# Three input buffers, input scaled in place, and scatters issued ahead of gathers in a two-layer selective-scan kernel

## What was changed

There are three x buffers in place of two, and x is loaded for the pair after next when the output of the pair before the present one has been stored. GpSimd multiplies x itself by the factor, in place, two pairs ahead; the scaled weights and their semaphores go, and TensorE reads the plain weights `inw`. ScalarE's last pass over x divides the factor out again (`PRM_S` for `PRM_A`). In GpSimd's list a cycle now is: scale x of pair i+2, scatter all of pair i+1, gather both heads of pair i. It waits for the completion of its scatters once a pair (before: every 4), and of its gathers once a head (before: every 4). The addition of the bias to the rows moves from VectorE to GpSimd, the first tap of the convolution from VectorE to ScalarE, and the block weights of a head are split off in VectorE's list. The order of all lists changes with it. The loads of C use 8 DMAs a pair, before 16. The loops over pairs are unrolled, and the scratch for the descriptors of dynamic DMAs is set to 4096 bytes. The constants that only the prologue needs are kept in another buffer, and `xf` is doubled.

```diff
-        xb = [sb("xb0", NB * CT * N), sb("xb1", NB * CT * N)]
-        wsc = sb("wsc", NB * CT * 2 * C)
+        xb = [sb(f"xb{par}", NB * CT * N) for par in range(XB)]
...
+            def cycle(i):                                  # SyncE
+                if 0 < i < PH - 2:
+                    for b in range(NB):
+                        sp.wait_ge(out_stored[(i - 1) % XB][b], 16 * ((i - 1) // XB + 1))
+                        load_x(i + 2, (i + 2) % XB, b)
                 for h in range(H):
+                    store_y(i, h)
+                if i < PH - 1:
                     store_c(i + 1)
                     load_rows(i + 1)
+                    load_c(i + 1)
+                for b in range(NB):
+                    store_out(i, b)
...
+            def scale_x(i):                                # GpSimd
+                hold(pcur_ready, i + 1)
+                par = i % XB
                 for b in range(NB):
+                    hold(x_in[par][b], x_loads(i))
+                    for ct in range(CT):
+                        last = nc.gpsimd.tensor_scalar(x_view(par, b, ct), x_view(par, b, ct),
+                                                       v(pcur, (par * NB + b) * PRM_W + PRM_P + ct, (1, 1)), 0.0, ALU.mult, ALU.add)
+                    last.then_inc(x_scaled, 1)
 
             def scatter(i, tiles):
                 for nt in tiles:
 
+                    hold(x_drained, i * X_U + NT + nt + 1)
+                    d = v(stage, nt * H * ROW + NB * P, (ROW, H), (NB, K1), (1, NB))
+                    nc.gpsimd.tensor_tensor(d, d, v(small, DBCB, (K1, H), (1, K1), (0, NB)), ALU.add).then_inc(stage_ready, 1)
                     hold(stage_ready, i * NT + nt + 1)
...
-                    if nt % 2:
+                    if nt == NT - 1:
 
                         hold(rows_scattered, 256 * i + 32 * (nt + 1))
...
-                    if nt % 4 == 3:
-
-                        hold(y_gathered[h], 128 * i + 16 * (nt + 1))
+                hold(y_gathered[h], 128 * (i + 1))
+
+            def cycle(i):
+                if i < PH - 2:
+                    scale_x(i + 2)
+                if i < PH - 1:
+                    scatter(i + 1, range(NT))
+                for h in range(H):
+                    gather(i, h)
...
-            def cycle(i, par, half):                       # TensorE
+            def cycle(i):
...
                 pe.wait_ge(r_ready, i * 2 + 2)
                 segments(i, 0)
+                if more:
+                    project(i + 1, 1, last)
+                    last = four(a_drained, (i + 2) * A_U)
+                chunk_sums(i, 0, 0)
+                segments(i, 1)
+                if more:
+                    rows(i + 1, 0, before_t)
+                    before_t = (x_drained, (i + 1) * X_U + NT)
+                chunk_sums(i, 0, 1)
                 for k in range(AHEAD):
                     turn(i, 0, k, before_t)
+                before_t = (t_drained, i * T_U + AHEAD)
+                if i:
+                    gate(i, par, range(0, 2), last)
                 if more:
+                    rows(i + 1, 1, before_t)
+                    before_t = (x_drained, (i + 2) * X_U)
...
+                results(i, 0, before_t, last, AHEAD, lambda: chunk_sums(i, 1, 0))
...
+                results(i, 1, (t_drained, i * T_U + 8), last, 0, lambda: None)
...
+                residual(i, par, range(0, 6), last)
+                turn_back(i, 0, (t_drained, (i + 1) * T_U), (0,))
+                residual(i, par, range(6, 7), last)
+                turn_back(i, 0, None, (1,))
+                residual(i, par, range(7, 8), last)
+                last = four(e_drained, (i + 1) * E_U)
+                if i < PH - 2:
+                    project(i + 2, 0, last)
+                    last = four(a_drained, (i + 2) * A_U + 4)
+                turn_back(i, 1, None)
+                output(i, last)
...
-    nc = _bacc.Bacc("TRN2", target_bir_lowering=False, num_devices=1)
+    nc = _bacc.Bacc("TRN2", target_bir_lowering=False, num_devices=1, dynamic_dma_scratch_size=4096)
```

More of the change, by code:

```diff
@@ L44 @@
 EEW = TOT + Q * CPT
-CONST_WIDTHS = dict(ident=P, after=P, upto=P, ones=P, group=P, before=P, notbefore=P,
-                    fromstart=L, chunk=CPT, causal=P, diag=L, gridcol=2 * NT)
+CONST_WIDTHS = dict(ident=P, after=P, upto=P, ones=P, fromstart=L, chunk=CPT, causal=P, diag=L, gridcol=2 * NT,
+                    group=P, before=P, notbefore=P)
+SETUP_ONLY = ("group", "before", "notbefore")
 CONST_AT = {}
@@ L53 @@
     _at += _width
-CONST_W = _at
-PRM_P, PRM_A, PRM_B, PRM_BIAS, PRM_W = 0, 2, 4, 6, 12
+SETUP_W = sum(CONST_WIDTHS[_name] for _name in SETUP_ONLY)
+CONST_W = _at - SETUP_W
+PRM_P, PRM_S, PRM_B, PRM_BIAS, PRM_W = 0, 2, 4, 6, 12
 def constants():
@@ L97, in build @@
         CH = 4
+        XB = 3
         cst = sb("cst", CONST_W)
@@ L149, in build @@
         c_stored = sem("c_stored")
-        crow_in = [sem(f"crow_in{h}") for h in range(H)]
+        crow_in = sem("crow_in")
         y_stored = [sem(f"y_stored{h}") for h in range(H)]
@@ L216, in last_phase, with ends_next, x_loads @@
             return isinstance(i, int) and i == PH - 1
+        def ends_next(i):
+            return isinstance(i, int) and i >= PH - 2
         def residual_at(i):
             return stage if last_phase(i) else rs
[L222 to L228, removed]
+        LOADS = [(k + XB) % PH for k in range(PH)]
+        seen = [0] * XB
+        PARKED = []
+        for k in range(PH):
+            par = (k + XB - (PH - XB) % XB) % XB
+            seen[par] += 1
+            PARKED.append((LOADS[k], par, seen[par]))
+        def x_loads(i):
+            return 16 * (seen[i % XB] + i // XB)
         def x_view(par, b, ct, off=0, n=N):
@@ L259, in _ @@
             sp.dma_start(v(small, OUTB, (1, 2)), outb_d).then_inc(weights_in, 16)
-            for b in range(NB):
-                load_x(1, 1, b)
+            load_for_statistics(1)
             sp.dma_start(v(inw, 0, (3 * C, CT), (1, 3 * C)), inw_d).then_inc(weights_in, 16)
@@ L269, in _ @@
             sp.dma_start(v(xp, 664, (1, C), parts=E), b2_d).then_inc(weights_in, 16)
[L270 to L276, removed]
+            for k in range(2, PH):
+                load_for_statistics(k)
             def store_c(i):
@@ L293, in load_rows, with load_c @@
                                  bass.AP(xt_d, off, [[ROW, P], [P * ROW, H * NT], [1, width]])).then_inc(loaded, 16)
-            def load_c(i, turned):
+            def load_c(i):
                 sp.wait_ge(c_stored, 16 * (i + 1))
-                wait(sp, y_full, turned)
+                if not first(i):
+                    sp.wait_ge(y_full, i * Y_U)
                 run = L * S * NB
[L300 to L303, removed]
@@ L305, in store_out, with store_y @@
-            def store_out(i, par, b):
+                for c in range(CPT):
+                    sp.dma_start(v(crow, 0, (run, H * NT), (1, run), parts=L, p0=c * L),
+                                 bass.AP(cd_d, c * run, [[0, L], [CPT * run, H * NT], [1, run]])).then_inc(crow_in, 16)
+            def store_y(i, h):
+                sp.wait_ge(r_drained, i * R_U + (h + 1) * 4)
+                sp.dma_start(bass.AP(yt_d, h * N * NB * P, [[NB * P, P], [P * NB * P, NT], [1, NB * P]]),
+                             v(rs, h * NT * NB * P, (NB * P, NT), (1, NB * P))).then_inc(y_stored[h], 16)
@@ L330, in _ @@
+                for b in range(NB):
+                    store_out(i, b)
             store_c(0)
             load_rows(0)
[L332 to L339, removed]
+            load_c(0)
+            for i in range(PH):
+                cycle(i)
@@ L340, in _ @@
+            for i in range(PH - XB, PH):
                 for b in range(NB):
-                    sp.wait_ge(out_stored[par][b], 16 * (PH // 2))
+                    sp.wait_ge(out_stored[i % XB][b], 16 * (i // XB + 1))
         @block.gpsimd
@@ L406, in gather @@
                         in_offset=bass.IndirectOffsetOnAxis(ap=idx[:, k:k + 1], axis=0)).then_inc(y_gathered[h], 16)
-                    if nt % 4 == 3:
-                        hold(y_gathered[h], 128 * i + 16 * (nt + 1))
-            def cycle(i, par, half):
[L412 to L434, removed]
+                hold(y_gathered[h], 128 * (i + 1))
[6 more added lines that the diff above has]
+                    gather(i, h)
+            scale_x(0)
+            scale_x(1)
             hold(ranks_ready, 1)
             scatter(0, range(NT))
-            hold(pcur_ready, 2)
-            weights_x(1, 1, 0)
-            phases(pool, cycle)
+            for i in range(PH):
+                cycle(i)
         @block.scalar
@@ L614, in output @@
                                              bias=v(small, OUTB + ot, (1, 1))).then_inc(o_drained, 1)
-            def cycle(i, par, half):
-                more = not last_phase(i)
+            def cycle(i):
+                par, nxt = i % XB, (i + 1) % XB
+                more = i < PH - 1
                 decays(i, 0)
```

(151 more changed lines are left out.)

225 lines of the change are left out of this document (84 added, 141 removed).

## What the kernel has to compute

```python
# layer 0
g = gn(x)                                   # group norm
s0 = sigmoid(mixture of small experts of mean(g))     # one scale per image and channel
x = x + g * s0
# layer 1
xz = silu(in_proj_w @ gn(x) + in_proj_b)    # 768 channels
x_ssm, res, gate = split(xz, 3)
xf = silu(depthwise_conv3(x_ssm) + dw_b)    # along the tokens
dbc = dbc_w @ xf + dbc_b                    # per head: dt, B_t (8), C_t (8)
x_h, dt, B_t, C_t = all gathered along the tokens by perm[head]
y_h = selective_scan(x_h, softplus(dt), -exp(A_log), B_t, C_t, D)
y = y_h gathered by the inverse of perm
y = y * silu(gate) + res
x = x + silu(out_proj_w @ y + out_proj_b)
```

## Where the time went without the edit

| what | value |
| --- | --- |
| median of 3 runs | 1135.19 us |
| profiled execution: its time, its span | 1131.97 us, 1130.1 us |
| TensorE busy | 841.9 us (74%) |
| VectorE busy | 619.5 us (55%) |
| ScalarE busy | 548.2 us (49%) |
| GpSimd busy | 381.1 us (34%) |
| granted TensorE clock, mean | 0.875 |
| HBM traffic | 142.62 MB, mean 126 GB/s |

### Profiler output for the unedited kernel

How to read it: one execution, slowest core, us unless ns; L and a number is a source line. 1 busy time by engine, 2 the same in 40 slices (tenths; PEclk the granted TensorE clock), 3 DMA queues, 4 the chain that set the end, 5 groups by cost and what they waited for, 6 DMA issues and landing times.

```text
span 1130.1 us, 12852 instructions
## 1 busy us (share of the span) xinstructions
PE 841.9 (74%) x3988; PEld 539.9 (48%) x3988; DVE 619.5 (55%) x1184; ACT 548.2 (49%) x1055; POOL 381.1 (34%) x356
## 2 busy tenths in 40 slices
PE   2029835977799868966897869986897789887846
PEld 0025515743476435732584346743574348544533
DVE  5966217832785249533882278443873378326623
ACT  4824423534655446543554464454553475545531
POOL 0001330353425513552435432552345342550140
PEclk9558775988899889988999989898998899998978
DMA  9830172234913293227623391328432581329122
GB/s 342 324 146 1 52 159 36 76 107 124 241 54 99 82 223 127 97 70 184 161 66 109 105 254 60 99 69 204 132 111 81 150 205 60 107 74 232 47 89 88
DMA packets 112061, 142.62 MB, mean 126 GB/s; under 512 B 41705, under 2 KB 91122, under 8 KB 111986
## 3 DMA queue, kind: packets, MB, share of 16 engines
q1 hardware_dynamic: 99698, 105.91, 34.3%
q0 software_dynamic: 12288, 35.80, 9.7%
HBM read 89.12 MB, written 53.61 MB: 126 GB/s over the span
## 4 chain that ended last, share of the span: by engine, by line
PE 27%; DMA 24%; issue 15%; POOL 12%; DVE 10%; SPq 7%; ACT 4%; POOLq 0%; another core or an unknown queue 0%; DVEq 0%; ACTq 0%
PE pj L1173 11%; DMA xb<-in_x 9%; DMA xt_scratch<-stage,idx 7%; POOL crow L404 6%; DMA crow<-yt_scratch,idx 6%; POOL xt_scratch L390 5%; SPq L302 4%; PE pj L1241 3%; PE st L1220 3%; PE tp L1196 2%; ACT big L523 2%; PE pj L1251 2%; DMA yt_scratch<-rs 2%; PE tp L1194 2%; DVE rs L747 1%
## 5 line engine op out<-in xcount | busy, mean ns | idle before, releaser
L1173 PE MATMUL pj<-xb,wsc 128*128 128x512 f32 x768 | 387.9, 650 | 44.5 <-DMA xb<-in_x 24.7
L1173 PEld LDWEIGHTS pj<-xb,wsc 128*128 128x128 f32 x768 | 153.5, 211 | 207.0 <-issue 198.7
L404 POOL DMA_INDIRECT crow<-yt_scratch,idx x128 | 147.0, 1149 | 285.5 <-DMA yt_scratch<-rs 187.8
L358 POOL TENSOR_SCALAR wsc<-inw,pcur 128x256 f32<-128x256 f32 x96 | 99.4, 1049 | 321.7 <-PE pj L1173 214.9
L390 POOL DMA_INDIRECT xt_scratch<-stage,idx x128 | 134.4, 1050 | 115.3 <-issue 40.9
L1303 PE MATMUL pj<-gt,outw 128*128 128x512 f32 x256 | 111.3, 593 | 0.1
L1049 DVE TENSOR_TENSOR gt<-tp,gt 128x512 f32<-128x512 f32 x64 | 42.0, 687 | 110.8 <-PE tp L1293 94.6
L535 ACT COPY stage<-tp 128x256 f32<-128x256 f32 x128 | 47.7, 373 | 93.0 <-PE tp L1196 71.9
L523 ACT ACTIVATE big<-sg,small 128x400 f32<-128x400 f32 x128 | 63.7, 609 | 55.8 <-PE sg L1206 39.5
L1293 PE MATMUL tp<-cst,crow 128*128 128x128 f32 x256 | 43.3, 319 | 61.5 <-DMA crow<-yt_scratch,idx 58.6
L908 DVE SCALAR_TENSOR_TENSOR xf<-xs,small,xf 128x1024 f32<-128x1024 f32 x64 | 83.0, 1296 | 2.3
(11 more groups left out here) (190 smaller groups left out, 1203.7 us busy)
## 6 DMA issues: line engine op xcount, KB each, us to landing
xb<-in_x SPq DMA_DIRECT2D x32, 1024.0 KB, 7.3
xp<-xt_scratch SPq DMA_DIRECT2D x8, 2048.0 KB, 10.4
crow<-cd_scratch SPq DMA_DIRECT2D x128, 128.0 KB, 11.1
yt_scratch<-rs SPq DMA_DIRECT2D x16, 1024.0 KB, 4.4
out<-xb SPq DMA_DIRECT2D x16, 1024.0 KB, 11.5
xp<-xt_scratch SPq DMA_DIRECT2D x8, 272.0 KB, 4.8
xt_scratch<-stage,idx POOLq DMA_INDIRECT x128
crow<-yt_scratch,idx POOLq DMA_INDIRECT x128
```

The lines of the kernel that those rows point to most:

```text
L358: last = nc.gpsimd.tensor_scalar(v(wsc, (b * CT + ct) * 2 * C + slot * C, (1, C)), v(inw, ct * 3 * C + col, (1, C)), v(pcur, (par * NB + b ...
L404: pool.indirect_dma_start(out=v(crow, k * NB * P, (1, NB * P)), out_offset=None, in_=yt_d.ap()[0:(h + 1) * N], in_offset=bass.IndirectOffs ...
L1173: last = nc.tensor.matmul(o[:, :], v(wsc, (b * CT + ct) * 2 * C + slot * C + ot * P, (1, P)), x_view(par, b, ct, nt * HALF, HALF), start=( ...
```

## Timing with the edit

Faster: a run takes 3.8% less time than it did.

The change makes the kernel faster: 1101.67 us (median of 4, 1089.22 to 1117.18) against 1136.76 (median of 4), ratio 0.9618 with a 95% interval of 0.9538 to 0.9697. The ratio compares executions of the fast state, for the changed kernel 1089.22 and 1096.62 us, while the one profiled here, 1106.73 us, is one of two in a slower state, some 14 us longer, so gains read from its trace are smaller than those of the ratio and losses larger.

The account below looks back on a forecast made before the run. TensorE's work of 100 to 104 us was the floor of a 123 us cycle, with 20 us from slow transfers. Seven cycles 13 us shorter and 6 us of prologue: 1135 - 91 + 6 = 1050 us, between 990 and 1125.

Parts of the forecast that it names:

- the sum: Whole kernel: seven cycles 13 us shorter, less 6 us in the prologue: 1135 - 91 + 6 = 1050 us.
- the path: Steady cycle before: slow transfers from last scatter through x's load, projection, results, store, gathers and scatters add 20 us.
- TensorE's wait for the gathers: Steady cycle: the gathers may end 5 to 8 us later than TensorE wants them.
- The step that failed: Steady cycle: x loaded almost a cycle earlier, scatters ahead of gathers, softplus ready in time; new cycle 110 us, 13 less.
- The terms of GpSimd's list: GpSimd, each cycle: scaling x 18 us, scatters and gathers some 45 with gaps, bias additions perhaps 6; about 75 needed.
- A steady cycle of 110 us: Steady cycle: 110 us, 13 less than about 123, with TensorE's own work of 100 to 104 us as floor.
- The prologue: Prologue: gives back some 6 us, since scaling x takes longer than scaling weights.
- Scaling x: GpSimd, each cycle: four operations of 128x1024 at 4.5 us each, 18 us where the weights took 14.6.
- The strongest way to a slower kernel: GpSimd's order: store, load, scaling, scatter, gather, output form a ring of about 124 us, perhaps 128, or 1175 total; slower 0.10.

## Review

### Why the prediction was right in the time and wrong in the cause

**The main cause of the outcome is that GpSimd waits less often for its own indirect DMAs.** It makes the kernel before faster by 5.5% when it is done alone (ratio 0.9449, 1075.46 us), and taking it out of the changed kernel turns the gain into a loss (1.0211, 1165.93 us):

| ratio to the kernel before | waits every 4 | waits once a pair or head |
| --- | --- | --- |
| the rest as before | 1 | 0.9449 |
| the rest changed | 1.0211 | 0.9618 |

Down the columns the rest of the change costs 2.1 and 1.7 points (per cent of the time before); along the rows the waits give 5.5 and 5.9. Each wait that went had left GpSimd idle for about 2.5 us where 0.3 is enough, with nothing of its list done in the meantime. That list, gathers and scatters in a row, stands on the chain of waits near the end of the cycle in both kernels: with the waits gone from the old kernel, the stretch from the first gather to the end of the last scatter became 7.1 us shorter (63.1 to 56.0) and the mean cycle 7.0 (123.4 to 116.4). The Trainium skill, "DMA: Bandwidth & Descriptors", section "Anatomy of one DMA — SWDGE (gpsimd) path", gives a DMA of this path a fixed cost of about 2.0 us, most of it the confirmation of the write. The trace agrees with it in size: 2.4 to 2.8 us of idle time per wait, transfer included.

**The time and the direction** came out within the forecast: 1050 us was predicted with a range of 990 to 1125, and 1101.67 was measured, a gain of 3.8% by the ratio where 7.5% was forecast. Some of the sum held: x left the path, and TensorE's wait for the gathers, forecast at 5 to 8 us, was 6.1 in one cycle and 3.9 in another. But that the time fell at all was luck as far as the sum goes: without the fewer waits, which the sum left out, the same change took 1165.93 us, slower than before and outside the range.

**The step that failed** is the one that took the gain from x and from the order: "The change takes x off this path [...] and puts the scatters ahead of the gathers". It happened: TensorE's waits for x and for softplus went to nothing. But the load of x, read as 17.3 us of the path, had held TensorE for 4.3 us in a cycle only, and softplus for 8.4, and what took their place on the path cost more: the rest of the change, without the waits, costs 1.7 to 2.1 points. Only with the bias additions on VectorE again is it worth something, 1.5 points (0.9297 against 0.9449). And scatters and gathers were priced "as before", 45 us with their gaps. In the kernel before they took 63.1 us from the first gather to the end of the last scatter, with a gap of about 2.5 us behind every fourth one, and the change took five of these gaps out of each cycle. The waits, the one part of the change that was shown to pay by itself, had no term in the sum. (The terms of GpSimd's list, 18, 45 and 6 us, add up to 69 and not to the 75 written; and the same scatters and gathers stand at 28 and 29 us in the prediction's way to a slower kernel.)

**A steady cycle of 110 us** was forecast, 13 less than before. One of the six steady cycles came to 111.5, the mean was 119.5. Two costs stand in between, and both were shown:

- The bias additions on GpSimd were priced at 6 us a cycle. The stretch from the first of them to the first gather took 40.8 us; with the additions back on VectorE it took 27.1. That is 13.7 us: each tile has an addition of 0.9 us in the mean, a hand-over of 0.8 to 1.1 us before the scatter where 0.3 stood, and the wait behind the last scatter was 5.0 us in place of 2.5. Some of it only moved, as the first scatter then waits for VectorE's additions; the gathers came 7.2 us earlier in the cycle. With this one part undone the kernel took 1058.58 us (ratio 0.9297), 3.2 points better than the change, and the first cycle ended at 271.6 us instead of 286.2.
- TensorE's clock was not in the sum. In five of six cycles of the profiled execution the granted clock fell to 0.5, the 1.2 GHz level, at the wait of 2.39 us for the block weights early in the cycle; the same 90 matmuls took 18.6 us there and 10.7 in the cycle without the fall. That execution is not alone in it: in the kernel with the additions on VectorE the granted clock was 0.58 in the same stretch of a cycle (508 to 525 us). The rows of the next pair come out of these matmuls, and GpSimd's scatters wait for them. With matmuls put into the wait the kernel took 1072.23 us (ratio 0.9430), although the filling itself delayed the chunk sums by some 2.5 us a cycle. With the additions on VectorE and the filling together it took 1041.71 us (0.9173).

**The prologue** was to give back 6 us, for the scaling of x. Up to the end of the first cycle 15.6 were lost. The fewer waits hide part of that: the kernel before with them alone ends its first cycle at 258.0 us, so the rest of the change loses 28.2. Of these 14.6 came back when the additions alone went to VectorE again (271.6). For the other 13.6 no cause is shown: the first scatter starts at 132.6 us there, at 124.5 in the kernel before with the fewer waits, and of the scaling only 1.1 us stands on the chain ahead of the first projection.

**Scaling x** was priced too high, at 18 us a cycle, and took 6.7: four operations of 1.68 us, where the weights had taken 14.6 in twelve of 1.23 us. Those 1.23 us, from which the 4.5 were estimated, are a mean of operations of 0.47 to 2.60 us, so they are not the price of a shape. x was there early enough for GpSimd: after the scaling it still stood idle for 13.2 us until the rows came.

**The strongest way to a slower kernel** was named as a ring in GpSimd's order, with 1175 us. With only the waits put back, the kernel took 1165.93 us, close to it, but not by the whole ring: of it the scatters and gathers stand on the chain of waits, at 74.0 us with the additions, while store, load and scaling don't, as GpSimd stood idle for 10.7 us between the scaling and the first addition. The fewer waits are what keeps the change clear of that time.

**The last cycle** won 17.6 us (112.7 to 95.1), more than any other. It has no scatter to make. TensorE waited 17.8 us for the gathers and 8.5 for softplus in it before, and for neither in the changed kernel, which waits 7.2 us for block weights and 4.0 for the weights of the results instead. It waited for x in neither, so the early load is not what is won there; in the kernel before with only the fewer waits this cycle took 106.4 us, so most of what is won comes with the rest of the change; which part of it isn't shown.

What stays open: x's early load was not run without the new order, as GpSimd's list needs x two pairs ahead. What decides whether the clock falls in a given cycle isn't known; the same wait went by without a fall in one of six. The unrolled loops and the smaller scratch for descriptors had no run of their own; the fewer waits alone paid with the scratch and the loops of before. Nor had the loads of x: the three pairs that the prologue loads last stay in their buffers, so x is loaded 26 times in place of 32. Of the waits left in GpSimd's list two stand on the chain, behind the scatters and behind the gathers of the first head; they held it for 5.0 and 4.8 us in one cycle, and no kernel was run without them.

### What to carry to other kernels

Before pricing a new order, look in the engine's own timeline for idle gaps that stand between its own instructions: a completion wait inside a list is a term of its own, and taking it out may be worth more than the reordering that comes with it. Work moved to an engine that ends the cycle is priced with its hand-overs and its neighbours, not with its busy time. A change of many parts is best taken apart in both directions, one part alone and one part undone; here the part that pays by itself is a change of two wait conditions. A piece of the chain is not worth its length: the engine behind it may have waited for only a part of it, as TensorE did for x.

### What the runs showed of the hardware that was not expected

- The time of a GpSimd elementwise operation is not set by its shape alone: a scaling of 128x256 took from 0.47 to 2.60 us (mean 1.23) in a steady cycle of the kernel before, one of 128x1024 from 1.12 to 2.08 (mean 1.68) in the changed kernel. In the prologue, with less beside it, eight of 128x1024 took 8.77 us, 1.1 each.
- GpSimd and VectorE slow each other. The same 16 scatters and 8 additions took 35.8 us in the changed kernel (443.58 to 479.37), beside a busy VectorE, and 28.7 (384.70 to 413.42) in the kernel with the gathers first, where VectorE was waiting for most of it; single additions ran from 0.31 to 1.99 us. Four taps of the convolution on VectorE took 7.61 us beside the scaling of x and 5.11 elsewhere in the cycle. The Trainium skill, "SBUF — State Buffer", section "Who interferes with whom", says that a VectorE instruction with two SBUF inputs contends with a GpSimd instruction that reads SBUF; these numbers agree.
- A wait of TensorE of 2.39 us was followed by some 18 us at the 1.2 GHz level, though TensorE had work throughout: 18.60 us busy in a window of 18.60 at a granted clock of 0.51.
